# A latent attention loop: the norm of the values as a quadratic form, and a new order of exponentials, pieces and low parts

## The chip, the cores and the metric

The kernel runs on one core of one Trainium2 chip. The metric is the device time of one execution in microseconds (us). A core has five engines with queues of their own: TensorE (PE, its weight loads shown apart as PEld), VectorE (DVE), ScalarE (ACT), GpSimd (POOL) and SyncE (SP, which issues the DMAs). They meet only by semaphores.

## The reference

A two-layer model: an n-gram embedding, a retention layer, a mixture of experts, a plain attention and, last, a latent feed-forward layer. The change lies in the last one. With x of shape 2 x 1024 x 128, G = 8 groups, H = 16 heads in each, L = 100 latents:

```python
q = (xn @ Wq_w + Wq_b).reshape(b, s, G, H, DQK)
...
kc = jnp.einsum('bsd,bsl->bld', k, w).reshape(b, L, G, DQK)
vc = jnp.einsum('bsd,bsl->bld', v, w).reshape(b, L, G, DV)
qk = jnp.einsum('bsghd,blgd->bghsl', q, kc) * (1.0 / DQK ** 0.5)
att = jax.nn.softmax(qk, axis=-1)
z = jnp.einsum('bghsl,blgd->bsghd', att, vc).reshape(b, s, G * H * DV)
zn = _l2norm(z, G * H * DV) * wz_g1
h1 = jax.nn.silu(zn @ wz_w1 + wz_b1)
```

So each of 128 heads has its own softmax over 100 latents, z has 16384 columns, and one norm is taken over all of them.

## The kernel before

Four phases follow each other; the last, `latent`, begins at about 1190 us and has a preparation (up to 1262 us) and the latent loop. All matrices are kept as a rounded high part and a low part (`PARTS`), so that a product is three matmuls: high by high, high by low, low by high.

The loop works through 512 head steps: two batches, two halves of 512 tokens, 128 heads. Heads go in groups `q` of five (26 groups, the last of three heads); one group and one half is a block of five steps, head 0 to head 4, and a group of ten steps is called a period here. For a block, four tiles of 128 tokens get scores (`score(k)`: three matmuls of 500 columns into `ps_s`, two banks in turn), a maximum, exponentials, a sum and its reciprocal, and GpSimd writes the weighted `att` (`weight`). The last of five heads is also spread by ScalarE (`copy_last`) into 25 spare rows beside each of the other four, so that its product needs no step.

For a head step `n` TensorE turns four tiles into `ps_t` (`turn`, one bank); ScalarE casts them to the high part of `attT` (`high`), VectorE makes the low part (`low`); `add` (six matmuls, none for head 4) adds the head's share of h1 into `ps_h`; `reduce_heads` makes z of this head in `ps_z` with three matmuls against `vc`. ScalarE squares it, GpSimd adds the square into `zz` (`add_squares`). `turn(n + 1)` waits until `low(n)` has read `ps_t`. `attT` has two buffers.

The order on each engine is that of its Python loop over `n`. TensorE: scores of this step, a piece, `add(n)`, `turn(n + 1)`, `reduce_heads(n)`. The pieces are made for the group after: `make_wk` (scaled queries by keys) and three of `make_share` (values by output weights: two, two and one heads), each in a score bank that is free. ScalarE casts a piece ahead of the next tile (`high_wk`, `high_share`), VectorE makes its low part. Tables give the step of everything: `scored_at` (8, 7, 5, 4 steps ahead of the block), `wk_at`, `share_at`, `wq_at`, `vc_at`. Half of the tiles are `direct`: ScalarE takes the exponentials of each head from the bank with the maximum as bias; the other half is shifted by VectorE first (`shift`) and goes through one exponential.

VectorE's loop in step `n`: maximum and shift of the tile scored, low parts of a piece, sum and reciprocal of the tile before (`total`), `low(n + 1)`, and `mean_wq`, the mean of the query weights of a coming group.

## Time and profile before

| what | value |
|---|---|
| median of 3 runs | 2972.56 us (2964.77 to 2979.16) |
| profiled execution | 2968.72 us, span 2966.9 us |
| mean granted TensorE clock | 0.963 |
| PE, DVE, ACT, POOL busy over the span | 93%, 73%, 62%, 70% |
| latent loop | from about 1283 to 2943 us |

The busy shares are means over phases with different limits; what counts for this change is the stretch of the loop, which takes over half of the span. TensorE's clock is given as a share of 2.4 GHz, so 0.5 would be its lower level of 1.2 GHz for a whole stretch.

### The profile page before, as it was taken

The numbers are of one execution on the slowest core, as the hardware profiler recorded it, in microseconds if no ns is written. First come the engines' busy times: TensorE is split into PE (matmuls) and PEld (weight loads), VectorE is DVE, ScalarE is ACT, GpSimd is POOL, SyncE is SP. The second block draws the span as 40 slices with busy tenths as digits, with TensorE's granted clock in tenths as the row PEclk, the third lists the DMA queues.
The fourth block names the chain that finished last, engine by engine and source line by source line (L and its number), as shares of the span: only waits on it lengthen the run. The fifth ranks groups of instructions, "written<-read, shape, count | busy, mean of one in ns | idle before, by whom it ended". The sixth has DMA issues, their size and how long they took to land.

```text
span 2966.9 us, 45313 instructions
## 1 busy us (share of the span) xinstructions
PE 2768.7 (93%) x14694; PEld 2270.3 (77%) x14726; DVE 2163.0 (73%) x3811; ACT 1853.5 (62%) x4190; POOL 2063.1 (70%) x1502
## 2 busy tenths in 40 slices
PE   5799796969999999689999999999999999999998
PEld 3477575968888888578888888888887787788886
DVE  4799896357666776677777777777787877877775
ACT  2688684336666665256666666666666666666663
POOL 7699692017777777267777777777676777777773
PEclk8899997989999999799999999999999999999998
DMA  2222120000000000111011101111110010101100
GB/s 85 67 77 78 47 60 29 1 29 1 1 1 1 1 1 1 65 36 46 33 36 47 35 34 46 36 39 38 36 45 35 33 36 33 53 33 36 46 20 8
DMA packets 46855, 102.76 MB, mean 35 GB/s; under 512 B 10788, under 2 KB 24892, under 8 KB 45984
## 3 DMA queue, kind: packets, MB, share of 16 engines
q1 hardware_dynamic: 45088, 96.73, 9.9%
q0 software_dynamic: 1536, 3.15, 0.4%
q8 instruction: 121, 1.98, 0.3%
q14 instruction: 110, 0.90, 0.1%
HBM read 80.17 MB, written 1.05 MB: 27 GB/s over the span
## 4 chain that ended last, share of the span: by engine, by line
PE 49%; DVE 4%; issue 2%; ACT 1%; POOL 1%; POOLq 0%; ACTq 0%; DVEq 0%
PE lat_ps_h L2284 18%; PE lat_ps_z L2295 10%; PE lat_ps_s L2234 8%; PE lat_ps_t L2263 7%; PE lat_ps_s L2250 3%; PE lat_ps_s L2241 2%; DVE latm_attT L1919 1%; POOL lat_zz L1865 1%; DVE latm_top L1897 0%; DVE latm_tot L1911 0%; ACT latm_sc L2095 0%; DVE lat_wq_sum L1926 0%; DVE lat_wq_sum L1924 0%; DVE lat_share L1938 0%; ACT lat_share L2137 0%
## 5 line engine op out<-in xcount | busy, mean ns | idle before, releaser
L1852 POOL TENSOR_TENSOR latm_att<-latm_sc,latm_tot 128x500 f32<-128x500 f32 (+1 forms) x416 | 420.7, 1011 | 420.0 <-DVE latm_tot L1913 408.5
L2284 PE MATMUL lat_ps_h<-latm_attT,lat_share 125*128 125x512 f32 (+1 forms) x2472 | 674.7, 407 | 7.8 <-DVE latm_attT L1919 3.9
L1865 POOL TENSOR_TENSOR lat_zz<-lat_zz,lat_zsq 128x512 f32<-128x512 f32 x507 | 656.8, 1295 | 20.3 <-ACT lat_zsq L2123 12.8
L2116 ACT CAST latm_attT<-lat_ps_t 125x512 fp32r<-125x512 f32 (+1 forms) x512 | 301.4, 589 | 504.3 <-PE lat_ps_t L2263 504.3
L2284 PEld LDWEIGHTS lat_ps_h<-latm_attT,lat_share 125*128 125x128 f32 (+1 forms) x2472 | 465.0, 190 | 122.8 <-DVE latm_attT L1919 13.8
L1919 DVE TENSOR_TENSOR latm_attT<-lat_ps_t,latm_attT 125x512 fp32r<-125x512 f32 (+1 forms) x512 | 351.2, 686 | 215.3 <-ACT latm_attT L2116 214.5
L2295 PE MATMUL lat_ps_z<-latm_attT,lat_vc 100*128 100x512 f32 x1536 | 484.7, 424 | 0.0
L1055 POOL TENSOR_SCALAR mha_probs<-mha_probs,mha_inv 128x1024 f32<-128x1024 f32 x128 | 364.4, 2848 | 112.5 <-DVE mha_inv L1276 112.5
L2234 PE MATMUL lat_ps_s<-lat_wk,lat_xr 128*128 128x500 f32 (+1 forms) x1248 | 352.2, 391 | 11.3 <-PEq L97 4.8
L2263 PEld LDWEIGHTS lat_ps_t<-ident,latm_att 128*125 128x125 f32 (+1 forms) x2048 | 284.4, 175 | 64.3 <-POOL latm_att L1852 16.7
L372 POOL TENSOR_TENSOR ret_probs<-ret_probs,ret_shared 128x1024 f32<-128x1024 f32 x128 | 305.3, 2417 | 39.2 <-ACT ret_probs L580 39.2
L2123 ACT ACTIVATE lat_zsq<-lat_ps_z 128x512 f32<-128x512 f32 x512 | 311.3, 608 | 12.6 <-PE lat_ps_z L2295 4.5
L2263 PE MATMUL lat_ps_t<-ident,latm_att 128*125 128x128 f32 (+1 forms) x2048 | 314.8, 276 | 1.8 <-DVE latm_attT L1919 1.7
L1897 DVE TENSOR_REDUCE latm_top<-lat_ps_s 128x5 f32<-128x500 f32 (+1 forms) x416 | 277.6, 667 | 22.2 <-PE lat_ps_s L2234 5.0
L2234 PEld LDWEIGHTS lat_ps_s<-lat_wk,lat_xr 128*128 128x128 f32 x1248 | 235.9, 191 | 68.8 <-issue 7.4
L1911 DVE TENSOR_REDUCE latm_tot<-latm_sc 128x5 f32<-128x500 f32 (+1 forms) x416 | 272.4, 655 | 2.3 <-ACT latm_sc L2087 2.3
L2095 ACT ACTIVATE latm_sc<-lat_ps_s,latm_top 128x100 f32<-128x100 f32 x1024 | 264.0, 357 | 11.9 <-DVE latm_top L1897 11.9
L2295 PEld LDWEIGHTS lat_ps_z<-latm_attT,lat_vc 100*128 100x128 f32 x1536 | 251.8, 190 | 22.2
L1210 ACT CAST mha_probsT<-mha_psT 128x512 fp32r<-128x512 f32 x256 | 137.9, 590 | 155.6 <-PE mha_psT L1123 154.3
L1283 DVE TENSOR_TENSOR mha_probsT<-mha_psT,mha_probsT 128x512 fp32r<-128x512 f32 x256 | 164.6, 684 | 95.7 <-ACT mha_probsT L1210 95.7
L1107 PE MATMUL mha_psS<-mha_keys,mha_xr 128*128 128x512 f32 x768 | 209.1, 407 | 1.2 <-ACT mha_probs L1201 1.2
L1138 PE MATMUL mha_psO<-mha_probsT,mha_v 128*128 128x512 f32 x768 | 201.2, 398 | 0.2 <-issue 0.2
(371 smaller groups left out, 4829.2 us busy)
## 6 DMA issues: line engine op xcount, KB each, us to landing
lat_w_in<-in_w_fives SPq DMA_DIRECT2D x52, 640.0 KB, 4.2
lat_wq_in<-in_wq_fives SPq DMA_DIRECT2D x52, 320.0 KB, 2.9
ret_shared<-in_decay SPq DMA_DIRECT2D x16, 960.0 KB, 5.0
lat_share<-lat_share SPq DMA_DIRECT2D x200, 50.0 KB
ret_qk_head<-ret_qk_parts SPq DMA_DIRECT2D x256, 32.0 KB, 2.0
moe_w<-in_W SPq DMA_DIRECT2D x2, 1024.0 KB, 4.9
ret_xpos<-in_xpos_q SPq DMA_DIRECT2D x1, 1024.0 KB, 5.4
ret_xpos<-in_xpos_k SPq DMA_DIRECT2D x1, 1024.0 KB, 8.4
```

The lines of the kernel that those rows point to most:

```text
L372: nc.gpsimd.tensor_tensor(probs[:, k % 4].rearrange("p (j s) -> p j s", j=TB), probs[:, k % 4].rearrange("p (j s) -> p j s", j=TB), decay[ ...
L1055: nc.gpsimd.tensor_scalar(probs[:, step % 4], probs[:, step % 4], inv[:, step % TB:step % TB + 1], None, ALU.mult).then_inc(s["normed"], 1)
L1852: nc.gpsimd.tensor_tensor(att[:, k % SLOTS].rearrange("p (j l) -> p j l", j=QH)[:, 0:n, 0:L], sc[:, u, 0:n * L].rearrange("p (j l) -> p j ...
L1865: nc.gpsimd.tensor_tensor(dst, dst, zsq[:, n % 2], ALU.add).then_inc(s["zz_added"], 1)
L1897: e.tensor_reduce(top[:, k % 2, 0:n], src, AX.X, ALU.max, negate=True).then_inc(s["topped"], 1)
L1919: e.tensor_tensor(attT[0:w, n % 2, 1], ps_t[0:w, :], attT[0:w, n % 2, 0].bitcast(F32), ALU.subtract).then_inc(s["attT_ready"], 1)
L2116: e.copy(attT[0:w, n % 2, 0], ps_t[0:w, :]).then_inc(s["attT_high"], 1)
L2123: e.activation(zsq[:, n % 2], ps_z[:], ACT.Square).then_inc(s["squared"], 1)
L2234: mm = e.matmul(ps_s[:, k % 2, cols], xr[:, x_part, tile * P:(tile + 1) * P], wk[:, q % 2, w_part, cols], start=(i == 0), stop=(i == 2))
L2263: mm = e.transpose(ps_t[0:w, i * P:(i + 1) * P], att[:, (k + i) % SLOTS, j * ROWS:j * ROWS + w], ident[:])
L2284: mm = e.matmul(ps_h[:, f, c, :], share[0:w, q % 2, w_part, cols], attT[0:w, n % 2, a_part], start=(n % NS in (0, QH) and (a_part, w_part) ...
L2295: mm = e.matmul(ps_z[:], vc[:, v_part, group(q, j)], attT[0:L, n % 2, a_part], start=(i == 0), stop=(i == 2))
```

## The change

1. The norm no longer makes z. In the preparation the products of the values with themselves (`gram`, 100 x 100 for each group and batch) are made into `forms`; in the loop `reduce_heads` multiplies `forms` by `attT` with two matmuls instead of three, and VectorE's new `weigh` adds the column `linear` and multiplies by `attT`, which gives per latent what GpSimd adds up. ScalarE's `square` is gone. `weigh(n - 1)` stands in step `n` behind `low(n)`; `reduce_heads(n)` waits for it, and so does `high(n + 1)`.
2. All tiles are `direct`; for tiles at head 3 or head 4 the exponentials come one step later than the scores (`exped_at`).
3. In one tile of four ScalarE makes the sum too (`accum_out`), and VectorE only the reciprocal.
4. The third tile of a block is scored 6 instead of 5 steps ahead, pieces stand at other steps, always in the score bank that was not scored last, and behind `add`. Where the piece of the step before sits in the bank that is scored now, `add` goes ahead of the scores.
5. `low` is the first thing in VectorE's step, `mean_wq` the last of the step, and it is done for the first 26 groups only (kept in `wq_shift`).

```diff
-            direct = lambda k: k % 4 >= 2
-            summing = lambda k: False
+            direct = lambda k: True
+            summing = lambda k: k % 4 == 1
...
-                scored_at.append(first_step(q, c) - ((6, 6, 5, 4) if behind else (8, 7, 5, 4))[i])
+                scored_at.append(first_step(q, c) - ((6, 6, 5, 4) if behind else (8, 7, 6, 4))[i])
...
+            idle = lambda n: 0 <= n < K and full(steps[n][0]) and steps[n][2] == QH - 1
+            exped_at = [n + 1 if (idle(n) or idle(n + 1)) and k + 2 < KT and scored_at[k + 2] > n + 1 else n for k, n in enumerate(scored_at)]
...
-                    share_at[begins[q - 1] + ((1, 3) if q == FIVES - 1 else (3, 4, 8) if full(q - 1) else (1, 2, 4))[i]] = (q, i)
+                    share_at[begins[q - 1] + ((1, 3) if q == FIVES - 1 else (1, 2, 7) if full(q - 1) else (1, 2, 4))[i]] = (q, i)
...
+                def weigh(n):
+
+                    q, half, j = steps[n]
+                    mine = group(q, j)
+                    e.wait_ge(s["z_ready"], START + n + 1)
+                    if n >= 2:
+                        e.wait_ge(s["zz_added"], START + n - 1)
+                    e.scalar_tensor_tensor(zsq[0:L, n % 2], ps_z[0:L, :], linear[:, mine:mine + 1], attT[0:L, n % 2, 0].bitcast(F32),
+                                           ALU.add, ALU.mult).then_inc(s["z_weighed"], 1)
...
-                    e.wait_ge(s["squared"], START + n)
+                    e.wait_ge(s["z_weighed"], START + n)
                     e.wait_ge(s["attT_ready"], START + n + 1)
-                    for i, (v_part, a_part) in enumerate(PARTS):
-                        mm = e.matmul(ps_z[:], vc[:, v_part, group(q, j)], attT[0:L, n % 2, a_part], start=(i == 0), stop=(i == 2))
+                    for part in range(2):
+                        mm = e.matmul(ps_z[0:L, :], forms[:, part, group(q, j)], attT[0:L, n % 2, part], start=(part == 0), stop=(part == 1))
...
+                    behind = n - 1 in returned.get(n, ())
+                    if behind and 0 <= n < K:
+                        add(n)
+                    for made in returned.get(n, ()):
+                        free_spare(made)
                     for k in scored(n):
                         score(k)
...
+                    if not behind and 0 <= n < K:
+                        add(n)
```

On TensorE, in a period in mid-loop, the steps of heads 3, 4 and 0 before (L2234 scores, L2250 a share piece, L2284 `add`, L2263 `turn`, L2295 the norm, L2241 the wk piece):

```order
L2234 MATMUL lat_ps_s<-lat_wk,lat_xr 128x500 x3
L2250 MATMUL lat_ps_s<-lat_w_in,lat_vcg 100x256
L2284 MATMUL lat_ps_h<-latm_attT,lat_share 128x512 x6
L2263 MATMUL lat_ps_t<-ident,latm_att 100x128 x4
L2295 MATMUL lat_ps_z<-latm_attT,lat_vc 128x512 x3
L2241 MATMUL lat_ps_s<-lat_kcT,lat_wq 128x100 x5
L2263 MATMUL lat_ps_t<-ident,latm_att 125x128 x4
L2295 MATMUL lat_ps_z<-latm_attT,lat_vc 128x512 x3
L2234 MATMUL lat_ps_s<-lat_wk,lat_xr 128x500 x3
L2284 MATMUL lat_ps_h<-latm_attT,lat_share 128x512 x6
```

and the same heads in the changed kernel (L2278 scores, L2328 `add`, L2307 `turn`, L2339 the norm):

```order
L2339 MATMUL lat_ps_z<-latm_attT,lat_forms 100x512 x2
L2328 MATMUL lat_ps_h<-latm_attT,lat_share 128x512 x6
L2278 MATMUL lat_ps_s<-lat_wk,lat_xr 128x500 x3
L2307 MATMUL lat_ps_t<-ident,latm_att 100x128 x4
L2339 MATMUL lat_ps_z<-latm_attT,lat_forms 100x512 x2
L2278 MATMUL lat_ps_s<-lat_wk,lat_xr 128x500 x3
L2307 MATMUL lat_ps_t<-ident,latm_att 125x128 x4
L2339 MATMUL lat_ps_z<-latm_attT,lat_forms 100x512 x2
L2328 MATMUL lat_ps_h<-latm_attT,lat_share 128x512 x6
L2307 MATMUL lat_ps_t<-ident,latm_att 125x128 x4
L2339 MATMUL lat_ps_z<-latm_attT,lat_forms 100x512 x2
```

Before, scores or a piece stand between the norm and every `add`. Now the `add` of head 3 and of head 0 stands directly behind the norm, the scores of head 3 behind it, and head 0 has none.

On VectorE, from the low part of head 0 on, before (L1919 `low`, L1897 maximum, L1911 sum, L1913 reciprocal, L1938 low part of a share piece, L1924 and L1926 the mean of the query weights):

```order
L1938 TENSOR_TENSOR lat_share<-lat_ps_s,lat_share 100x512
L1919 TENSOR_TENSOR latm_attT<-lat_ps_t,latm_attT 125x512
L1897 TENSOR_REDUCE latm_top<-lat_ps_s 128x5
L1911 TENSOR_REDUCE latm_tot<-latm_sc 128x5
L1913 RECIPROCAL latm_tot<-latm_tot 128x5
L1919 TENSOR_TENSOR latm_attT<-lat_ps_t,latm_attT 125x512
L1924 TENSOR_REDUCE lat_wq_sum<-lat_wq 128x5
L1926 SCALAR_TENSOR_TENSOR lat_wq_sum<-lat_wq_sum,lat_bq 128x5
L1897 TENSOR_REDUCE latm_top<-lat_ps_s 128x5
```

and in the changed kernel, from the end of head 2 to the low part of head 0 (L1966 `low`, L1975 `weigh`, L1943 maximum, L1958 sum, L1960 reciprocal, L1981 and L1983 the mean, L1995 low part of a share piece):

```order
L1995 TENSOR_TENSOR lat_share<-lat_ps_s,lat_share 100x512
L1981 TENSOR_REDUCE lat_wq_sum<-lat_wq 128x5
L1983 SCALAR_TENSOR_TENSOR lat_wq_shift<-lat_wq_sum,lat_bq 128x5
L1966 TENSOR_TENSOR latm_attT<-lat_ps_t,latm_attT 125x512
L1975 SCALAR_TENSOR_TENSOR lat_zsq<-lat_ps_z,lat_linear,latm_attT 100x512
L1943 TENSOR_REDUCE latm_top<-lat_ps_s 128x5
L1966 TENSOR_TENSOR latm_attT<-lat_ps_t,latm_attT 100x512
L1975 SCALAR_TENSOR_TENSOR lat_zsq<-lat_ps_z,lat_linear,latm_attT 100x512
L1943 TENSOR_REDUCE latm_top<-lat_ps_s 128x5
L1958 TENSOR_REDUCE latm_tot<-latm_sc 128x5
L1960 RECIPROCAL latm_tot<-latm_tot 128x5
L1966 TENSOR_TENSOR latm_attT<-lat_ps_t,latm_attT 125x512
```

The mean was behind a low part and is now ahead of that of head 3; between the low parts of heads 4 (100 rows) and 0 there stood the low part of a piece, and now there are four operations.

## Rows read from the trace of the kernel before

**Rows 1.** Stretches: start:end, us, busy us (and count) of PE, PEld, DVE, ACT, POOL, granted clock, DMA share, GB/s

```profile
296.00:370.00 74.00, 56.55 (x309) 43.70 (x316) 62.66 (x74) 49.75 (x87) 51.51 (x21) 0.91 0.17 51
1600.00:1700.00 100.00, 100.00 (x516) 83.11 (x515) 76.46 (x141) 68.94 (x181) 77.03 (x69) 1.00 0.11 37
```

**Rows 2.** Chain that ended last, one period of the loop: start us, us, what

```profile
1530.22 1.09 PE lat_ps_s L2241 x10
...
1532.47 0.69 PE lat_ps_s L2234 x3
1533.16 1.40 PE lat_ps_h L2284 x6
1534.55 0.44 PE lat_ps_t L2263 x4
1534.99 0.70 PE lat_ps_z L2295 x3
...
1542.83 0.86 PE lat_ps_s L2250 x4
...
1558.77 0.43 PE lat_ps_s L2250 x2
...
1561.74 1.09 PE lat_ps_s L2241 x10
```

**Rows 3.** Timeline, a step without scores: start us, us, engine, line, operation [idle before]

```profile
2904.34 0.59 ACT L2116 CAST latm_attT<-lat_ps_t 100x512 fp32r<-100x512 f32 x1 [1.25 <-PE lat_ps_t L2263]
...
2904.96 0.69 DVE L1919 TENSOR_TENSOR latm_attT<-lat_ps_t,latm_attT 100x512 fp32r<-100x512 f32 x1 [0.80 <-ACT latm_attT L2116]
2904.98 1.22 PEld L2284 LDWEIGHTS lat_ps_h<-latm_attT,lat_share 100*128 100x128 f32 x6 [0.42 <-ACT latm_attT L2116]
...
2906.48 0.60 PE L2263 MATMUL lat_ps_t<-ident,latm_att 128*125 128x128 f32 x4
...
2907.12 0.59 ACT L2116 CAST latm_attT<-lat_ps_t 125x512 fp32r<-125x512 f32 x1 [1.35 <-PE lat_ps_t L2263]
```

**Rows 4.** Timeline, a step in which the low part is late

```profile
2152.59 0.67 DVE L1897 TENSOR_REDUCE latm_top<-lat_ps_s 128x5 f32<-128x500 f32 x1
...
2153.18 0.66 DVE L1911 TENSOR_REDUCE latm_tot<-latm_sc 128x5 f32<-128x500 f32 x1
...
2153.87 0.19 DVE L1913 RECIPROCAL latm_tot<-latm_tot 128x5 f32<-128x5 f32 x1
2153.98 0.65 DVE L1919 TENSOR_TENSOR latm_attT<-lat_ps_t,latm_attT 125x512 fp32r<-125x512 f32 x1
...
2154.68 0.74 PE L2284 MATMUL lat_ps_h<-latm_attT,lat_share 125*128 125x512 f32 x2 [0.26 <-DVE latm_attT L1919]
...
2155.90 0.59 ACT L2116 CAST latm_attT<-lat_ps_t 125x512 fp32r<-125x512 f32 x1 [0.57 <-PE lat_ps_t L2263]
```

**Rows 5.** Single lines of VectorE: ns min/median/max, first and last start, forms

```profile
L1257 DVE SCALAR_TENSOR_TENSOR mha_keys<-mha_psT,mha_bqk,mha_keys x30: 749/751/753, 671.4 to 1133.6; 128x512 fp32r<-128x512 f32 x30
L1924 DVE TENSOR_REDUCE lat_wq_sum<-lat_wq x51: 809/810/823, 1270.8 to 2862.4; 128x5 f32<-128x640 f32 x51
L1926 DVE SCALAR_TENSOR_TENSOR lat_wq_sum<-lat_wq_sum,lat_bq x51: 164/204/1045, 1271.6 to 2863.3; 128x5 f32<-128x5 f32 x51
```

**Rows 6.** ScalarE: two groups (busy us, mean ns, idle before), then two timeline rows

```profile
L2095 ACT ACTIVATE latm_sc<-lat_ps_s,latm_top 128x100 f32<-128x100 f32 x1024 | 264.0, 357 | 11.9 <-DVE latm_top L1897 11.9
...
L2106 ACT ACTIVATE latm_att<-latm_sc,latm_tot 128x100 f32<-128x100 f32 x400 | 160.2, 400 | 4.4 <-PE lat_ps_t L2263 3.9 <-DVE latm_tot L1913 0.6
...
2008.00 1.28 ACT L2095 ACTIVATE latm_sc<-lat_ps_s,latm_top 128x100 f32<-128x100 f32 x5
...
905.64 0.20 ACT L1201 ACTIVATION_READ_ACCUMULATOR mha_probs<-mha_psS,mha_negmax 128x1 f32 x1
```

**Rows 7.** VectorE in the preparation: one line (ns), and a timeline row

```profile
L1595 DVE TENSOR_TENSOR latw_w_tok<-lat_ps_z,latw_tk x1: 574/574/574, 1227.9 to 1227.9; 128x400 f32<-128x400 f32 x1
...
1256.62 2.42 DVE L1660 TENSOR_TENSOR lat_vc<-latw_hidT,lat_vc 100x1024 fp32r<-100x1024 f32 x2
```

More of the change, by code:

```diff
@@ L1666, in _ @@
                                     ALU.subtract).then_inc(s["share_ready"], 1)
+                for nth, i in enumerate(GRAMS):
+                    mine = fours(i)
+                    e.wait_ge(form_high, START + nth + 1)
+                    c.then(e.scalar_tensor_tensor(work[:, mine], gram_view(i), 2.0, forms[:, 1, mine].bitcast(F32), ALU.mult, ALU.subtract))
+                    c.then(e.tensor_tensor(work[:, mine], work[:, mine], four(halves[:, 1]), ALU.mult))
+                    e.wait_ge(upper_ready, START + nth + 1)
+                    e.tensor_tensor(forms[:, 0, mine], work[:, mine], upper[:, mine], ALU.add)
         with ExitStack() as late:
@@ L1762, in rooting, with spare_index, uses_spare @@
                 return done
+            def spare_index(n):
+                return (last_scored(n) + 1) % 2
             def spare_bank(n):
-                return ps_s[:, (last_scored(n) + (1 if scored(n) else 0)) % 2]
-            def free_from(n):
-                return n + 1 if scored(n) else n + 2
+                return ps_s[:, spare_index(n)]
+            def uses_spare(n):
+                return n in wk_at or n in share_at or any(b == 0 for stage in ("norm", "wide", "power", "result") for i, b, c in due(n, stage))
+            taken = [m for m in range(-LEAD, scored_at[KT - 1] + 1) if uses_spare(m)]
+            scores_of = [[scored_at[k] for k in range(u, KT, 2)] for u in range(2)]
+            spare_of = {m: spare_index(m) for m in taken}
+            returned = {}
+            for m in taken:
+                later = [x for x in scores_of[spare_of[m]] if x > m] + [x for x in taken if x > m and spare_of[x] == spare_of[m]]
+                returned.setdefault(min(later + [scored_at[KT - 1] + 1]), []).append(m)
             def side(n, b, c):
@@ L2030, in finish @@
                                            ).then_inc(s["res_out"], 1)
-                for n in range(-LEAD, END):
-                    for k in scored(n)[:-1]:
+                for n in range(-LEAD, END + 1):
+                    if 0 <= n < K:
+                        low(n)
+                    if 1 <= n <= K:
+                        weigh(n - 1)
+                    for i, b, half in due(n - 1, "norm"):
+                        if b == 1:
+                            keep_norm(i, half, side(n - 1, b, half))
+                    for i, step in rooting(n - 1, "root"):
+                        root_of_norm(i, *units[i], step)
+                    for i, b, half in due(n - 1, "scale"):
+                        if b == 1:
+                            scale_h(i, half, side(n - 1, b, half))
+                    for i, b, half in due(n - 1, "gate"):
+                        gate(i, half)
+                    for i, b, half in due(n - 1, "power"):
+                        if b == 1:
+                            keep_power(i, half, side(n - 1, b, half))
+                    for i, step in rooting(n - 1, "power_root"):
+                        root_of_power(i, units[i][1], step)
+                    for i, b, half in due(n - 1, "out"):
+                        finish(i, b, half)
+                    for k in scored(n):
                         shift(k)
-                        total(k - 1)
-                    for k in scored(n)[-1:]:
-                        shift(k)
+                    for k in finished(n):
+                        total(k)
                     if n in wk_at:
@@ L2052, in _ @@
                         project(i, half, result_bank(n, b, half))
-                    for k in finished(n)[-1:]:
-                        total(k)
-                    if 0 <= n + 1 < K:
-                        low(n + 1)
-                    if n - 2 in wq_at:
+                    if n - 2 in wq_at and wq_at[n - 2] < NQ:
                         mean_wq(wq_at[n - 2])
@@ L2375, in _ @@
                     if n <= scored_at[KT - 1]:
-                        if any(due(n, stage) for stage in ("norm", "wide", "power", "result")):
-                            free_scores(last_scored(n) - (1 if scored(n) else 0))
                         tail(n)
-                    if 0 <= n < K:
-                        add(n)
                     if 0 <= n + 1 < K:
@@ L2464, in layout @@
     a["bk"], a["bv_cols"] = f["L1_ffn_Wkv_b"].reshape(2, G, D).transpose(0, 2, 1)
[L2465 removed]
+    above = np.triu(np.ones((L, L), np.float32), 1)
+    a["halves"] = np.stack([above + 0.5 * np.eye(L, dtype=np.float32), above.T], axis=1)
     a["aw1_b"], a["aw2"], a["aw2_b"] = f["L1_ffn_aw1_b"].reshape(L, 1), f["L1_ffn_aw2_w"], f["L1_ffn_aw2_b"].reshape(L, 1)
```

186 lines of the change are left out of this document (88 added, 98 removed).

## The prediction

> **What bounds the kernel now.** I read the busy times by stretch first [rows 1]: in the latent loop (about 1283 to 2915 us) TensorE has no idle time at a granted clock of 1.00, VectorE is busy for 76%, ScalarE 69%, GpSimd 77%. A busy share alone doesn't say that matmuls are the limit, so I read next the chain of work that ended last [rows 2]: it runs through TensorE alone, one group of matmuls directly behind the other, so every matmul taken out there would shorten the loop, as long as nothing else becomes late. One period (ten head steps, five heads by two halves) is the distance between two groups of L2241: 1530.22 to 1561.74, 31.5 us. There are about 51 periods (512 steps). The price of each group is in the same rows: scores 0.69, `add` (six matmuls on ps_h) 1.40, `turn` (four transposes) 0.44, the three matmuls of the norm 0.70, a wk piece 1.09, a share piece of two heads 0.86, of one 0.43.
>
> The third reading is what a step costs when nothing stands between norm and `add`. Near the end, where scores run out, there is such a step [rows 3]: the cast of the turned tile starts at 2904.34, `add` can begin only at 2904.98 (TensorE idle for 0.42 before it), `turn` ends at 2907.08, and the next cast starts at 2907.12. This round trip, cast to `add` to `turn` to cast, is 2.78 us, whatever the norm matmuls cost, for they lie inside its wait. In an ordinary step before the change the scores stand in front of `add` and cover the cast: the step is 0.69 + 1.40 + 0.44 + 0.70 = 3.23, above 2.78. So the slack over the round trip is only 0.45 us per step.
>
> **The change, part by part.**
>
> Norm as a quadratic form: one of three matmuls of 0.233 us (0.70 by three) leaves each step, 0.70 becomes 0.47. Over ten steps 2.33, over 512 steps 119 us, if TensorE stays the bound; its work in a period would be 29.2. ScalarE's square goes, and VectorE gets `weigh`, one operation with two tensor inputs and a column. The nearest row is the same operation from PSUM at 128x512: 0.75 in every one of 30 [rows 5]; I take 0.75.
>
> Order on TensorE: `add` now comes ahead of the scores in the steps of heads 2 and 3 (four of ten in a period), because the piece made one step earlier occupies the bank that these scores want. At head 0 there are no scores any more (third tile moved from 5 to 6 steps ahead). In these six steps `add` stands directly behind the norm, as in [rows 3], and whatever follows `add` before `turn` is added to the round trip:
> head 2: 2.78 + 0.69 + piece (0.43 or 0.86) = 3.90 and 4.33; head 3: 2.78 + 0.69 = 3.47, twice. Where a piece's own cast precedes the tile's on ScalarE I add 0.05.
> Head 1 keeps the scores in front: 0.47 + 0.69 + 1.40 + 0.44 + piece (1.09 or 0.86) = 4.09 and 3.86, plus 0.05 each.
>
> Heads 4 and 0 depend on VectorE. Head 4 has scores but no `add`; its low part must end before the next `turn`. Behind that low part VectorE now has in order: `weigh`, maximum, total, reciprocal, then the low part of head 0. By [rows 4]: low 0.65, `weigh` 0.67 (0.75 less an overlap of some 0.08, an estimate from maximum 0.67 long but 0.59 apart from the total), maximum 0.59, total 0.69, reciprocal 0.11: 2.71 from low part to low part. From cast to low part 0.62 [rows 3]; from the end of a late low part to the next cast 1.27 (2154.63 to 2155.90 [rows 4], last two matmuls and `turn`). So from the cast of head 4 to that of head 1: 0.62 + 2.71 + 0.65 + 1.27 = 5.25. TensorE alone would need 0.47 + 0.69 + 0.44 + 0.47 + 1.40 + 0.44 = 3.91. If VectorE cost nothing, the bound is one cast, low part and transposes (2.02, below) and one round trip: 4.8.
>
> Sum on ScalarE (second tile of four): it falls into the same place, between the casts of heads 0 and 1. Five exponentials without a sum take 1.28; one alone 0.357; reading an accumulator takes 0.20 [rows 6]. So five with it cost 5 x 0.46 to 5 x 0.56, 2.3 to 2.8; I take 2.5. In front stands the cast of head 0 (0.59 [rows 3], starting 0.62 + 0.65 + 0.75 = 2.02 behind that of head 4, where 0.75 is an estimate from the 0.60 of `turn` [rows 3] plus its start), behind them the copy of the fifth head (0.40 [rows 6]); so the cast of head 1 can start at 5.3 to 5.8. I take 5.3 for both engines together.
>
> Period after: head 1 8.05, head 2 8.28, head 3 6.94, heads 4 and 0 twice 5.3: 33.9, that is 2.4 more than 31.5; by 51 periods +122 us. The moved total on VectorE (0.69) and the dropped shifts (two in four tiles) relieve it, but it waits in just this place. All exponentials by head cost ScalarE 1.28 instead of 0.62 for two tiles; this lies beside other work, since the bank is wanted two steps later.
>
> Means of the query weights: only for the first 26 groups now, which saves VectorE work in the second half that is on no path. But in the first half they stand at head 2, before the low part of head 3 (before: behind it). A sum of 0.81 and an operation of 0.20 (median; 1.05 at worst) [rows 5] make that low part late by about 1.1; by the 1.27 behind it, that is 0.9 to 1.7 on the step, I take 1.05, 25 times: +26 us. If it were covered, 0.
> Here the range of the second operation comes from its rows. The Trainium skill, "SBUF — State Buffer" (section on the two separate sides), says that VectorE with two SBUF inputs and a GpSimd operation that reads SBUF lock each other out for a whole instruction; 0.164 to 1.045 us for one and the same form agrees. By it alone each of the 25 could cost the upper value, +43.
>
> Preparation: instead of the value products VectorE gets for each of four groups five chained and later three more operations on 100x400; the nearest full one is 0.57 [rows 7], the small ones some 0.17. 4 x (5 x 0.57 + 3 x 0.17 + gaps) is about 14; what goes is 2.42 [rows 7] and about 3 for the products. +9, and since exponentials hold the score banks longer in the lead-in, +3: 12, bounds 0 to 20.
>
> Sum against the profiled execution (2968.7; span 2966.9): 2968.7 + 122 + 26 + 12 = 3129. The median of the runs is 3.9 above it, their spread is 14; 3130.
>
> **The rivals.**
> *TensorE stays the bound.* If the casts were ready in all steps, only the work counts: 2968.7 - 119 + 12 = 2862, faster. For it: 100% busy in [rows 1] and a chain without any other engine. Against it: [rows 3] shows the wait of 0.42 with three norm matmuls still in place, so the third was worth nothing there; and six steps of ten now have that form. It needs a round trip under 2.31. Chance 0.11.
> *The gain and the waits cancel.* If the low part of head 0 were never late and the round trip were shorter by 0.2 than its row, the period is 31.5 to 31.8 and the time within 15 us of before. Chance 0.06.
> *The clock falls.* Waits of about half a microsecond now come six times in a period. Where TensorE was busy for 56.6 of 74 us, the granted clock was 0.91 [rows 1], that is, part of the time at 1.2 instead of 2.4 GHz. With 0.91 in the loop about a tenth of its 29.2 us per period runs at half speed, +3.1, by 51 +158: 3290. Against it: the wait in [rows 3] didn't slow the matmuls behind it. Chance 0.07. The Trainium skill, "TensorE: Matmul & The Clock Gate" (section on a second failure mode, cycling through PSUM banks), states that frequent small idle times between groups of matmuls can let the gate swing; no row here shows it inside this loop.
> *The waits are smaller.* No part of VectorE's queue and no mean is late: 4.8 twice, period 32.8, +66 us, 3035. It is the lower end of the forecast; the upper one is 5.8 twice (34.9, +173), means +43 and preparation +20: 3205.
>
> **How the numbers follow.** Forecast with its two ends 0.76, clock 0.07, even 0.06, faster 0.11. The likeliest is 3130. The range goes from 2990, just above the even case, to 3230, a little over the upper end, and leaves out faster, even and most of the clock case. About 0.5% (15 us) is what a measurement of this kernel can tell from no change: faster 0.11, same 0.06, slower 0.83.
>
> **What would show it.** In the trace of the changed kernel: the distance between two groups of wk (31.5 before) should be 33.9 in the second half and about 35 in the first; TensorE should wait for the cast at heads 0, 2 and 3 some 0.45 each time, and at head 0 for the low part instead; the step of head 3 should be 3.47 from cast to cast; the norm group 0.47. I am wrong if TensorE shows no idle time in the loop, if the low part of head 0 starts within 0.7 us of its cast, or if `add` begins less than 0.6 behind the start of its cast.

## The result and the profile after

The changed kernel takes 3151.15 us (median; 3144.88 to 3157.04) where the kernel before takes 2973.22 (2964.77 to 2979.16): a ratio of 1.0605, with a 95% interval from 1.0587 to 1.0623. It is slower by 178 us. The prediction was 3130, in a range from 2990 to 3230. The profiled execution has a span of 3154.3 us against 2966.9, so 187 us are to be found in the traces.

Stretches of the loop after, in the first and in the second half (columns as in [rows 1]):

```profile
1600.00:1700.00 100.00, 90.61 (x436) 66.47 (x436) 76.21 (x138) 57.21 (x207) 68.51 (x61) 1.00 0.10 35
2700.00:2800.00 100.00, 91.75 (x451) 67.77 (x449) 74.61 (x143) 57.97 (x207) 67.55 (x59) 1.00 0.12 41
```

Before, TensorE had no idle time in the loop [rows 1]. Now it is idle for 8 to 9% at a full clock, and no other engine is busier than 76%. So no engine's work alone is the bound: they wait for each other. The table of waits names for whom (1302 to 3080 us; columns: us in total, times, longest us; L2328 is `add`, L2172 the cast, L1966 the low part):

```profile
PEld lat_ps_h L2328 <- ACT latm_attT L2172: 143.2, 205, 1.5
PEld lat_ps_h L2328 <- DVE latm_attT L1966: 103.6, 168, 4.2
...
PE lat_ps_h L2328 <- ACT latm_attT L2172: 67.0, 304, 1.0
...
PE lat_ps_h L2328 <- DVE latm_attT L1966: 50.1, 42, 3.8
```

All four lines are about `add`: it waits for the cast and for the low part of the tile that was just turned. A weight load can wait while the matmuls ahead of it still run (0.72 against 0.26 on the matmuls in the step that follows), so the idle time of the matmuls themselves is in the two PE lines, 117 us. A single step shows it, head 3 in the second half (timeline, columns as in [rows 3]):

```profile
2773.55 0.59 ACT L2172 CAST latm_attT<-lat_ps_t 125x512 fp32r<-125x512 f32 x1
...
2774.19 1.22 PEld L2328 LDWEIGHTS lat_ps_h<-latm_attT,lat_share 125*128 125x128 f32 x6 [0.72 <-ACT latm_attT L2172]
...
2775.68 0.84 PE L2278 MATMUL lat_ps_s<-lat_wk,lat_xr 128*128 128x500 f32 x3
...
2776.36 0.60 PE L2307 MATMUL lat_ps_t<-ident,latm_att 128*100 128x128 f32 x4
...
2776.99 0.59 ACT L2172 CAST latm_attT<-lat_ps_t 100x512 fp32r<-100x512 f32 x1 [1.40 <-PE lat_ps_t L2307]
```

From the start of the cast to that of `add` it takes 0.64, as in [rows 3]; then come `add`, scores and `turn`, and the next cast is 3.44 behind the first. The same picture for heads 4, 0 and 1, with VectorE's queue in between (L1975 weighs, L1943 is the maximum, L1958 the sum, L1960 the reciprocal):

```profile
2776.99 0.59 ACT L2172 CAST latm_attT<-lat_ps_t 100x512 fp32r<-100x512 f32 x1 [1.40 <-PE lat_ps_t L2307]
...
2777.61 0.69 DVE L1966 TENSOR_TENSOR latm_attT<-lat_ps_t,latm_attT 100x512 fp32r<-100x512 f32 x1 [0.38 <-ACT latm_attT L2172]
...
2778.22 0.74 DVE L1975 SCALAR_TENSOR_TENSOR lat_zsq<-lat_ps_z,lat_linear,latm_attT 100x512 f32<-100x512 f32 x1
...
2778.88 0.67 DVE L1943 TENSOR_REDUCE latm_top<-lat_ps_s 128x5 f32<-128x500 f32 x1
...
2779.16 0.59 ACT L2172 CAST latm_attT<-lat_ps_t 125x512 fp32r<-125x512 f32 x1 [1.58 <-PE lat_ps_t L2307]
...
2779.47 0.66 DVE L1958 TENSOR_REDUCE latm_tot<-latm_sc 128x5 f32<-128x500 f32 x1
...
2780.27 0.65 DVE L1966 TENSOR_TENSOR latm_attT<-lat_ps_t,latm_attT 125x512 fp32r<-125x512 f32 x1
...
2780.97 0.30 PEld L2328 LDWEIGHTS lat_ps_h<-latm_attT,lat_share 125*128 125x128 f32 x2 [0.34 <-DVE latm_attT L1966]
...
2782.18 0.59 ACT L2172 CAST latm_attT<-lat_ps_t 125x512 fp32r<-125x512 f32 x1 [0.52 <-PE lat_ps_t L2307]
```

The low part of head 0 starts 1.11 behind its cast instead of 0.62, because four operations of VectorE stand ahead of it; the last two matmuls of `add` wait 0.34 for it. From the cast of head 4 to that of head 1 pass 5.19 us.

In the first half the mean of the query weights comes on top. Head 3 in one of its periods (L1981 and L1983 are the mean, L1911 is GpSimd's adding of the norm):

```profile
1705.27 1.20 PE L2328 MATMUL lat_ps_h<-latm_attT,lat_share 125*128 125x512 f32 x4 [0.26 <-ACT latm_attT L2172]
...
1705.37 0.81 DVE L1981 TENSOR_REDUCE lat_wq_sum<-lat_wq 128x5 f32<-128x640 f32 x1
...
1705.83 1.27 POOL L1911 TENSOR_TENSOR lat_zz<-lat_zz,lat_zsq 100x512 f32<-100x512 f32 x1
...
1706.22 0.90 DVE L1983 SCALAR_TENSOR_TENSOR lat_wq_shift<-lat_wq_sum,lat_bq 128x5 f32<-128x5 f32 x1
...
1707.04 0.68 DVE L1966 TENSOR_TENSOR latm_attT<-lat_ps_t,latm_attT 125x512 fp32r<-125x512 f32 x1
...
1707.77 0.99 PE L2328 MATMUL lat_ps_h<-latm_attT,lat_share 125*128 125x512 f32 x2 [1.30 <-DVE latm_attT L1966]
...
1709.81 1.05 PE L2307 MATMUL lat_ps_t<-ident,latm_att 128*100 128x128 f32 x4
```

Three things are to be seen. L1983, on 128x5 elements, takes 0.90 and ends when GpSimd's L1911 ends (1707.12 and 1707.10). The low part is late by the whole mean, and TensorE's matmuls wait 1.30. And the matmuls behind that wait run at half speed: two of `add` in 0.99, `turn` in 1.05 instead of 0.60. The wait stands in 24 of the first 25 periods (1.30 to 1.33 each), the half speed behind it in only eight of them; this is one of the eight.

Where the 187 us lie, from the starts of all 512 casts in both traces, which give the length of each period of ten steps (in parentheses that of most):

| part | before | after | difference |
|---|---|---|---|
| start to the first cast | 1280.2 | 1302.3 | 22.1 |
| first 25 periods | 787.3 (31.50 each) | 888.1 (35.12; the first 37.5, eight 36.1 to 36.6) | 100.8 |
| next 16, beside which the first batch's tail runs | 541.6 | 586.6 | 45.0 |
| next 9 | 286.4 (31.50; the last 34.4) | 302.6 (33.54; the last 34.2) | 16.2 |
| last 12 steps to the end | 71.3 | 74.7 | 3.4 |

Of the 22.1 the changed preparation has 9.4 (from the first matmul on the keys to the first scores 17.8 before, 27.1 after) and the lead-in to the first cast 4.7. The remaining 8.0 arise in the stages that the change doesn't touch: their last matmuls end between 1183 and 1198 us in the traces of this study, with the old preparation as with the new, so I take this for spread and not for an effect.

### The profile page after: what moved, and what is told of

The parts are those of the page before. It is cut to its first block, busy times and chain, and to the rows that moved or that the text cites. A ratio compares the mean times of both kernels' runs of the same rounds, so it can differ in the third digit from the quotient of the medians.

```text
span 3154.3 us, 45468 instructions
## 1 busy us (share of the span) xinstructions
PE 2792.7 (89%) x14266; PEld 2147.1 (68%) x14298; DVE 2260.0 (72%) x3984; ACT 1782.7 (57%) x5008; POOL 2068.4 (66%) x1510
## 3 DMA queue, kind: packets, MB, share of 16 engines
HBM read 79.84 MB, written 1.05 MB: 26 GB/s over the span
## 4 chain that ended last, share of the span: by engine, by line
PE 38%; ACT 7%; DVE 7%; issue 6%; POOL 2%; ACTq 0%; POOLq 0%; DVEq 0%
PE lat_ps_h L2328 19%; PE lat_ps_s L2278 7%; ACT latm_attT L2172 6%; PE lat_ps_t L2307 5%; PE lat_ps_s L2294 3%; DVE latm_attT L1966 3%; PE lat_ps_s L2285 2%; PE lat_ps_z L2339 1%; POOL lat_zz L1911 1%; DVE latm_top L1943 1%; DVE latm_tot L1958 1%; DVE lat_wq_sum L1981 1%; DVE lat_share L1995 1%; DVE lat_zsq L1975 0%; POOL latm_att L1898 0%
## 5 line engine op out<-in xcount | busy, mean ns | idle before, releaser
L2328 PE MATMUL lat_ps_h<-latm_attT,lat_share 125*128 125x512 f32 (+1 forms) x2472 | 706.5, 416 | 120.5 <-ACT latm_attT L2172 70.3
L1911 POOL TENSOR_TENSOR lat_zz<-lat_zz,lat_zsq 100x512 f32<-100x512 f32 x507 | 652.8, 1287 | 57.7 <-DVE lat_zsq L1975 46.8
L2328 PEld LDWEIGHTS lat_ps_h<-latm_attT,lat_share 125*128 125x128 f32 (+1 forms) x2472 | 431.9, 190 | 379.1 <-ACT latm_attT L2172 143.8
L2151 ACT ACTIVATE latm_sc<-lat_ps_s,latm_top 128x100 f32<-128x100 f32 x2048 | 567.7, 361 | 13.6 <-DVE latm_top L1943 13.6
L2172 ACT CAST latm_attT<-lat_ps_t 125x512 fp32r<-125x512 f32 (+1 forms) x512 | 301.2, 588 | 456.6 <-PE lat_ps_t L2307 448.8
L1966 DVE TENSOR_TENSOR latm_attT<-lat_ps_t,latm_attT 125x512 fp32r<-125x512 f32 (+1 forms) x512 | 347.6, 679 | 164.1 <-ACT latm_attT L2172 163.8
L1943 DVE TENSOR_REDUCE latm_top<-lat_ps_s 128x5 f32<-128x500 f32 (+1 forms) x416 | 277.0, 666 | 206.4 <-PE lat_ps_s L2278 205.4
L1975 DVE SCALAR_TENSOR_TENSOR lat_zsq<-lat_ps_z,lat_linear,latm_attT 100x512 f32<-100x512 f32 x512 | 379.7, 742 | 2.4 <-POOL lat_zz L1911 1.6
L2278 PE MATMUL lat_ps_s<-lat_wk,lat_xr 128*128 128x500 f32 (+1 forms) x1248 | 360.0, 399 | 20.7 <-PEq L97 9.7
L2339 PE MATMUL lat_ps_z<-latm_attT,lat_forms 100*100 100x512 f32 x1024 | 368.5, 441 | 1.5 <-DVE lat_zsq L1975 1.5
L2307 PEld LDWEIGHTS lat_ps_t<-ident,latm_att 128*125 128x125 f32 (+1 forms) x2048 | 283.5, 177 | 110.2 <-issue 74.1
L2307 PE MATMUL lat_ps_t<-ident,latm_att 128*125 128x128 f32 (+1 forms) x2048 | 322.6, 281 | 32.7 <-DVE latm_attT L1966 32.7
L2278 PEld LDWEIGHTS lat_ps_s<-lat_wk,lat_xr 128*128 128x128 f32 x1248 | 242.2, 196 | 84.8 <-issue 12.7
L2186 ACT CAST lat_share<-lat_ps_s 100x512 fp32r<-100x512 f32 (+1 forms) x151 | 77.7, 514 | 243.3 <-PE lat_ps_s L2294 243.3
L1958 DVE TENSOR_REDUCE latm_tot<-latm_sc 128x5 f32<-128x500 f32 (+1 forms) x312 | 204.5, 656 | 8.4 <-ACT latm_sc L2151 8.3
```

The source lines that it names most:

```text
L1911: nc.gpsimd.tensor_tensor(dst, dst, zsq[0:L, n % 2], ALU.add).then_inc(s["zz_added"], 1)
L1943: e.tensor_reduce(top[:, k % 2, 0:n], src, AX.X, ALU.max, negate=True).then_inc(s["topped"], 1)
L1966: e.tensor_tensor(attT[0:w, n % 2, 1], ps_t[0:w, :], attT[0:w, n % 2, 0].bitcast(F32), ALU.subtract).then_inc(s["attT_ready"], 1)
L1975: e.scalar_tensor_tensor(zsq[0:L, n % 2], ps_z[0:L, :], linear[:, mine:mine + 1], attT[0:L, n % 2, 0].bitcast(F32), ALU.add, ALU.mult).the ...
L2151: bend = e.activation(sc[:, k % 3, mine], ps_s[:, k % 2, mine], ACT.Exp, bias=top[:, k % 2, j:j + 1], accum_out=tot[:, k % 3, j:j + 1] if ...
L2172: e.copy(attT[0:w, n % 2, 0], ps_t[0:w, :]).then_inc(s["attT_high"], 1)
```

## The experiments

The theory (waiting): six of ten steps have nothing between norm and `add`, so the way from cast to `add` to `turn` to cast bounds them, the mean makes head 3 late in the first half, and VectorE's queue makes head 0 late. The rivals: TensorE's matmuls are still what counts; or the weighing that VectorE got is the cause, and the order is not.

**The mean behind the low part.**

```diff
                     if 1 <= n <= K:
                         weigh(n - 1)
+                    if n - 3 in wq_at and wq_at[n - 3] < NQ:
+                        mean_wq(wq_at[n - 3])
...
-                    if n - 2 in wq_at and wq_at[n - 2] < NQ:
-                        mean_wq(wq_at[n - 2])
```

> The changed kernel, with the mean of the query weights (two operations of VectorE, 25 times in the first half) one place later: behind the low part of head 3 and the weighing of head 2, ahead of the maximum of head 3. Theory: in the trace after, a period of the first half is 35.13 us and one of the second 33.53; the whole difference of 1.6 is the mean ahead of the low part, so 25 x 1.6 = 40 us go: 3151 - 40 = 3111. If the spells of half-speed TensorE in nine of the first-half periods (about 1.3 each) come from these waits too, another 12: 3099. Rival: the first half is slower for another reason (GpSimd scales and centres the query weights there, and the DMAs load them in both halves): no change, 3151 within 10. Third: the mean merely makes the maximum of head 3 and the low part of head 4 late instead: 3125 to 3145.

Measured: 3109.49 us, ratio to before 1.0457 (1.0437 to 1.0477), 42 less than the changed kernel. A period of the first half falls from 35.12 to 33.89, and behind the first period, which holds the end of the lead-in, none has more than 33.93: 25 x 1.23 = 31, and about 10 for the eight long periods. The theory's sum is right, its parts are not quite: 0.35 per period stay, for the mean makes the low part of head 4 late at its new place (the step of head 4 is 2.52 instead of 2.17), as the third expectation said. Stretches from 1300 to 2100 us with the mean granted clock, the changed kernel first, then this one:

```profile
1300.00:2100.00 800.00, 727.19 (x3405) 532.57 (x3405) 598.83 (x1076) 455.05 (x1620) 543.11 (x477) 0.98 0.10 34
```

```profile
1300.00:2100.00 800.00, 744.53 (x3574) 551.17 (x3574) 629.04 (x1128) 474.79 (x1688) 569.57 (x499) 1.00 0.10 35
```

The half-speed stretches of these periods went with the long wait, although the short waits of `add` for the casts of heads 0, 2 and 3 (0.16 to 0.26 on TensorE's matmuls) are all still there.

**A third norm matmul put back.**

```diff
+                    e.matmul(ps_z[0:L, :], forms[:, 0, group(q, j)], attT[0:L, n % 2, 0], start=True, stop=True)
                     for part in range(2):
```

> The changed kernel with a third matmul put back into the norm: the first of the two is done twice, the second time from zero, so the sum is the same and TensorE has its 0.233 us per step again. Theory (cast to add to turn to cast bounds the steps of heads 0, 2 and 3): the third matmul lies inside the wait for the cast there, and beside VectorE's queue at head 4, and only head 1 with the scores in front of add pays: 2 x 0.233 x 51 = 24 us, at most double: 3175 (3160 to 3200); the period goes from 33.5 to 34.0. Rival (TensorE's matmuls are the bound): 512 x 0.233 = 119 us more, 3270.

Measured: 3161.97 us, ratio 1.0630 (1.0607 to 1.0653), 11 more than the changed kernel. The intervals of the two overlap, but the periods tell them apart: that of the second half is 34.00 instead of 33.54, that of the first 35.59 instead of 35.12. This is two times 0.233: step by step (medians of the second half), the two of head 1 grow by 0.23 each, and no other changes by more than 0.01. At heads 2 and 3 the wait for the cast is shorter by just the third matmul, as in this step of head 3 (timeline): the weight load of `add` waits 0.49 here, 0.72 in the changed kernel.

```profile
2849.85 0.59 ACT L2172 CAST latm_attT<-lat_ps_t 125x512 fp32r<-125x512 f32 x1
...
2850.49 1.23 PEld L2328 LDWEIGHTS lat_ps_h<-latm_attT,lat_share 125*128 125x128 f32 x6 [0.49 <-ACT latm_attT L2172]
```

The 24 us expected became 11, since the eight long periods of the first half are gone here too (about 10 us). The long wait behind the mean is not gone: it stands at 1.31 (median), and still the granted clock doesn't fall between the lead-in and the end of the first half. So that wait alone is not what makes the clock fall. TensorE's matmuls are not the bound; eight of ten matmuls that the change saved are saved inside a wait.

**The kernel before with two norm matmuls.**

```diff
-                    for i, (v_part, a_part) in enumerate(PARTS):
-                        mm = e.matmul(..., start=(i == 0), stop=(i == 2))
+                    for i, (v_part, a_part) in enumerate(((0, 0), (0, 1))):
+                        mm = e.matmul(..., start=(i == 0), stop=(i == 1))
```

> The kernel before with two norm matmuls instead of three (the product of the values' low part is left out), everything else as it was, so the scores or a piece stand ahead of add. Theory: with scores in front TensorE is the bound and has 0.45 us of slack over the round trip in a step, so all of 512 x 0.233 = 119 us goes: 2973 - 119 = 2854, the period 31.5 becomes 29.2. Rival: other waits of before are nearly as late (VectorE's maximum and sum, ScalarE's square), and they take over: 2900 to 2973, the period 30 to 31.5.

Measured: 2879.09 us, ratio 0.9690 (0.9668 to 0.9712): 94 of 119 us. The period is 29.50, not 29.17. Eight of its steps are shorter by 0.23 to 0.27; the two of head 4, which have no `add`, by 0.00 and 0.06, and take 2.2 us here, before and in the changed kernel. In one of them the weight loads of `turn` wait for the tile that GpSimd weights (27.7 us in 49 times). In the old order the saved matmul is worth nearly all that it costs:

```profile
1600.00:1700.00 100.00, 99.52 (x514) 82.62 (x513) 80.68 (x150) 72.57 (x191) 82.54 (x73) 1.00 0.11 37
```

**The changed kernel with the pieces first.** `add` goes behind scores and pieces in every step; the tables of steps stay as changed.

```diff
-                    behind = n - 1 in returned.get(n, ())
-                    if behind and 0 <= n < K:
-                        add(n)
...
-                    if not behind and 0 <= n < K:
-                        add(n)
...
                     if n <= scored_at[KT - 1]:
                         tail(n)
+                    if 0 <= n < K:
+                        add(n)
```

> The changed kernel with TensorE's order of the kernel before: in each step scores, then piece, then add, then turn, then norm; add never goes ahead of the scores. Theory: at heads 2 and 3 scores or piece cover the cast again, by about 0.47 us in each of four steps of a period: 4 x 0.47 x 51 = 96 us less: 3055; the step of head 3 goes from 3.46 to 3.0. At heads 4 and 0 nothing changes (5.2 together). Rival: the scores now wait for the low part of the piece in their bank, which add ahead of them hid, and this wait takes the place of the one for the cast: 3130 to 3170, and TensorE's idle time stands before the scores.

Measured: 3203.15 us, ratio 1.0771 (1.0750 to 1.0791): 52 more, not 96 less. The step of head 3, which has no piece, came out as expected: 2.97 between the casts of the next fence. But in four steps of a period a piece now stands ahead of `add` (three share pieces and the wk piece) and must wait there, as this one of head 2:

```profile
2765.79 0.84 PE L2278 MATMUL lat_ps_s<-lat_wk,lat_xr 128*128 128x500 f32 x3
...
2767.34 1.11 PE L2294 MATMUL lat_ps_s<-lat_w_in,lat_vcg 128*100 128x256 f32 x4 [0.71 <-ACT latm_sc L2151]
...
2770.33 0.59 ACT L2172 CAST latm_attT<-lat_ps_t 125x512 fp32r<-125x512 f32 x1 [1.25 <-PE lat_ps_t L2307]
...
2773.30 0.59 ACT L2172 CAST latm_attT<-lat_ps_t 100x512 fp32r<-100x512 f32 x1 [0.94 <-PE lat_ps_t L2307]
```

It waits 0.7 for the exponentials of the tile in its bank (L2151), which by head last 1.29 and stand behind the cast on ScalarE. So a wait did take the place of the one removed, as the rival said, but another one than it named: not for the low part of the piece. The four steps with a piece became 4.4 to 5.1 (3.9 to 4.4 in the changed kernel). So only the step of head 3 shows what the place of `add` is worth by itself, 0.47. In the kernel before, half of the tiles are freed by VectorE's shift instead; that its pieces don't wait for this reason is argued from the code, not tried.

**The norm alone.** The kernel before, its order, tables, shifts and sums, with the new norm; the edit is shown against the changed kernel, whose order it takes back.

```diff
-            direct = lambda k: True
-            summing = lambda k: k % 4 == 1
+            direct = lambda k: k % 4 >= 2
+            summing = lambda k: False
...
+                        low(n + 1)
+                    if 0 <= n < K:
+                        weigh(n)
```

> The kernel before with the new norm alone (products in the preparation, two matmuls, weighing on VectorE right behind the low part, the mean for 26 groups); the order on TensorE, the tables of steps, the exponentials and the sums stay as before. Theory: the order was what cost the time, so TensorE's work (29.5 us per period with two norm matmuls in the run of before) is no longer hidden from the cast; but VectorE now has the weighing beside all sums and shifts: its 24.1 us per period before (0.765 of 31.5) plus ten times 0.67 is 30.8 in the first half, and 1.0 less in the second, more than TensorE's 29.5. So VectorE bounds: 2879 + 9 + 25 x 1.3 + 26 x 0.3 = 2928, up to 3010 if it also waits. Rival (the weighing on VectorE is the cause of the loss in the changed kernel, not the order): 3080 or more. Third: VectorE's queue is hidden: 2890.

Measured: 2965.54 us, ratio 0.9980 (0.9965 to 0.9995); periods 31.35 and 30.80. VectorE is now busy for 94% and TensorE no longer for all of the time:

```profile
1600.00:1700.00 100.00, 96.93 (x487) 76.58 (x485) 94.10 (x174) 56.52 (x152) 77.54 (x69) 1.00 0.11 37
```

That it is VectorE which eats up what TensorE saves is shown by the next run, which takes four sums per period off VectorE. So the weighing costs something, but it isn't what makes the changed kernel slow.

**The norm, and two sums of four by ScalarE.** As the last, with one line changed:

```diff
-            summing = lambda k: False
+            summing = lambda k: direct(k)
```

> As the run with the norm alone, and ScalarE also makes the sums of the two tiles of four whose exponentials it does by head anyway. Theory: VectorE loses four sums of 0.69 per period, 30.8 becomes 28.0, under TensorE's 29.5, and the period is 29.5 again: 2879 + 9 = 2888 (2880 to 2925), faster than both kernels. ScalarE gets 4 x 0.32 = 1.3 per period and loses ten squares. Rival: VectorE at 95% of the period is late for the low part again and again: 2930 to 2980.

Measured: 2920.42 us, ratio 0.9833 (0.9811 to 0.9856): 1.7% faster than the kernel before, clear of the noise, and faster than the changed one. The period is 30.1, TensorE is busy for 99% and VectorE for 90%:

```profile
1600.00:1700.00 100.00, 98.97 (x507) 80.34 (x505) 90.10 (x167) 63.28 (x225) 80.33 (x72) 1.00 0.10 37
```

**The sum of a tile one step earlier**, on top of the mean behind the low part.

```diff
-            finished = lambda n: [k - 1 for k in exping(n) if k > 0] + [KT - 1] * (n == exped_at[KT - 1] + 1)
+            finished = lambda n: [k for k in range(KT) if exped_at[k] + 1 == n]
```

> The run with the mean behind the low part (3109), and the sum and reciprocal of a tile stand in the step behind its exponentials, not behind those of the next tile: the sum of the first tile moves from head 4 to head 3. Theory (VectorE's queue between the low parts of heads 4 and 0 sets the two steps): 0.80 us less in this queue, so the two steps go from 5.2 to the bound of the casts, 4.8 to 4.95: 0.25 to 0.4 twice per period, 25 to 40 us less: 3070 to 3085. Rival: ScalarE's sum or the casts set these two steps: 3109 within 8. Third: at head 3 the sum makes the low part of head 4 late: 3120 or more.

Measured: 3151.14 us, ratio 1.0618 (1.0592 to 1.0643), 42 more than without it. The casts of heads 4, 0 and 1:

```profile
2871.67 0.59 ACT L2172 CAST latm_attT<-lat_ps_t 100x512 fp32r<-100x512 f32 x1 [1.40 <-PE lat_ps_t L2307]
...
2874.14 0.58 ACT L2172 CAST latm_attT<-lat_ps_t 125x512 fp32r<-125x512 f32 x1 [1.01 <-PE lat_ps_t L2307]
...
2876.99 0.59 ACT L2172 CAST latm_attT<-lat_ps_t 125x512 fp32r<-125x512 f32 x1 [0.62 <-PE lat_ps_t L2307]
```

From head 0 to head 1 it is 2.85 now (3.02 without the edit), close to the bare round trip of 2.78. But from head 4 to head 0 it is 2.47 (2.17): the sum now makes the low part of head 4 late. The mechanism of the third expectation is there, but in the steady periods the two effects nearly cancel (33.77; 33.89 and 33.54 without the edit). In the traces the 16 periods beside the first batch's tail are 41 us longer than without the edit, the rest a little shorter. In these periods TensorE's `add` waits 36.9 us for the low part, 18.5 without the edit (18 times each), and the granted clock is 0.95 instead of 0.98: 58 us at the lower level instead of 20, which can cost at most half of the difference, 19 us. Why the low part comes so late just there wasn't followed further.

**All sums back on VectorE**, in the changed kernel: `summing = lambda k: False`.

> The changed kernel with all sums on VectorE again (none by ScalarE). Theory: ScalarE's five exponentials with sums (1.6 us in the trace after, not the 2.5 of the prediction) end before the next cast is due, and VectorE has 0.7 us of room at head 0, where no maximum stands: no change, 3151 within 10. Rival 1 (ScalarE's sum sets the step from head 0 to head 1, as the prediction put it): 0.3 twice per period, 30 us less, 3120. Rival 2 (VectorE has no room): 0.7 twice per period, 70 us more, 3220.

Measured: 3149.63 us, ratio 1.0598 (1.0575 to 1.0622): no change. The sum on ScalarE neither costs nor brings anything in this order.

**The order alone.** The kernel before, its norm with three matmuls and ScalarE's square, in the changed order:

```diff
-            direct = lambda k: k % 4 >= 2
+            direct = lambda k: True
...
+                    behind = n - 1 in returned.get(n, ())
+                    if behind and 0 <= n < K:
+                        add(n)
...
                     for k in exping(n):
                         exponentials(k)
                     if 0 <= n < K:
                         square(n)
```

> The other half of the change: the kernel before with its own norm (three matmuls, ScalarE's square) and the changed order: tables of steps, add ahead of the scores, all exponentials by head, one sum in four on ScalarE, the low part first; the mean stands behind the low part of head 3, as in the run of 3109. Theory (no filler between norm and add): the casts at heads 2 and 3 are as far apart as in the changed kernel (3.90, 4.38, 3.46 twice), for the third norm matmul lies inside the wait; head 1 costs 4.09 and 3.86 plus 0.23 each; heads 4 and 0, without the weighing in VectorE's queue, 2.02 + 2.85 = 4.87 twice. Sum 33.4 against 31.5 before: 1.9 x 51 = 97 us: 3070 (3050 to 3110). Rival (the weighing is what makes the changed kernel slow): 2970 to 2990. Third (ScalarE, with square, casts and exponentials by head, is the bound): 10 x (0.59 + 0.61) + 8 x 1.28 + 8 x 0.40 = 25.4 per period and less than 31.5, so not expected; it would show as casts that begin late without a wait for TensorE.

Measured: 3114.74 us, ratio 1.0470 (1.0434 to 1.0506); periods of 34.12 in both halves. The casts of heads 3, 4, 0, 1 and 2:

```profile
2899.42 0.59 ACT L2129 CAST latm_attT<-lat_ps_t 125x512 fp32r<-125x512 f32 x1
...
2902.88 0.59 ACT L2129 CAST latm_attT<-lat_ps_t 100x512 fp32r<-100x512 f32 x1 [0.93 <-PE lat_ps_t L2273]
...
2905.05 0.59 ACT L2129 CAST latm_attT<-lat_ps_t 125x512 fp32r<-125x512 f32 x1 [0.88 <-PE lat_ps_t L2273]
...
2907.89 0.62 ACT L2129 CAST latm_attT<-lat_ps_t 125x512 fp32r<-125x512 f32 x1
...
2912.45 0.59 ACT L2129 CAST latm_attT<-lat_ps_t 125x512 fp32r<-125x512 f32 x1
```

The step of head 2, just before, is 4.36, and that of head 3 is 3.46 with three matmuls in the norm, as it is with two in the changed kernel. Heads 4 and 0 take 2.17 and 2.84 (expected 4.87 together), head 1 takes 4.56 here and 4.35 in the other half (expected 4.32 and 4.09). At the beginning of head 1's step, and of no other, TensorE's norm waits for ScalarE's square (L2136), which stands behind five exponentials with sums:

```profile
2907.14 0.62 ACT L2136 ACTIVATE lat_zsq<-lat_ps_z 128x512 f32<-128x512 f32 x1
...
2907.81 0.53 PEld L2305 LDWEIGHTS lat_ps_z<-latm_attT,lat_vc 100*128 100x128 f32 x3 [0.16 <-ACT lat_zsq L2136]
```

So the third expectation is true for one step of five, though by another sign than it named: it is not the cast that begins late but the norm. That is why it became 3115 and not 3070. The main point holds without the norm: the order, as a whole, costs 142 us on its own. The new norm in this order with the mean out of the way (3109) brings just 5 us of 119, which is within the spread of the two, or 14 without its longer preparation.

## Why the prediction was right

**The round trip** was right, and it was the step on which all rested. The step of head 3 was forecast at 3.47 and takes 3.46 (medians of the second half); head 2 was 3.90 and 4.38, and takes 3.89 and 4.37; head 1 was 4.14 and 3.91, and takes 4.11 and 3.89. The wait for the cast was forecast at some 0.45; at heads 2 and 3 it is 0.67 to 0.72 on the weight loads of `add` and 0.21 to 0.26 on its matmuls. That a wait of a step without scores [rows 3] foretells the steps of another order was an argument in the prediction; the third matmul that costs nothing in those steps, and the order alone that costs 142 us, show it.

**Heads 4 and 0** were forecast at 5.3 and take 5.2. VectorE's part was right: 2.66 from low part to low part, 2.71 in the sum from [rows 4]. ScalarE's part was mis-sized: five exponentials with their sums take 1.61 (2779.64 to 2781.25), not 2.5. The two durations of [rows 6] overlap: the read of the accumulator starts 0.24 behind its exponential of 0.35, and a pair takes 0.32:

```profile
2779.64 0.35 ACT L2151 ACTIVATE latm_sc<-lat_ps_s,latm_top 128x100 f32<-128x100 f32 x1
...
2779.88 0.20 ACT L2151 ACTIVATION_READ_ACCUMULATOR latm_sc<-lat_ps_s,latm_top 128x1 f32 x1
...
2779.98 0.34 ACT L2151 ACTIVATE latm_sc<-lat_ps_s,latm_top 128x100 f32<-128x100 f32 x1
...
2781.25 0.40 ACT L2162 ACTIVATE latm_att<-latm_sc,latm_tot 128x100 f32<-128x100 f32 x1
```

This term sets nothing, as the run with all sums back on VectorE shows, so the result didn't suffer; without it the forecast would have been 5.25 from VectorE alone.

The period is thus 33.54 in the second half, forecast 33.9: 2.03 more than before, by 51 about 104 us where the sum had 122. Most of the difference is 5.3 against 5.19, twice per period.

**The mean** was the worst sized term. The prediction took 0.20 for the second operation, the median of [rows 5], and its own upper value, 1.05, only for the range. All 25 of them after (columns as in [rows 5]):

```profile
L1983 DVE SCALAR_TENSOR_TENSOR lat_wq_shift<-lat_wq_sum,lat_bq x25: 164/907/912, 1288.3 to 2135.5; 128x5 f32<-128x5 f32 x25
```

At its new place 24 of the 25 meet GpSimd's adding of the norm and take 0.90 or 0.91; the first, in the lead-in with no adding beside it, takes 0.164. A period of the first half is 1.58 longer than one of the second, 25 x 1.58 = 40 us instead of 26. The distribution of before belonged to another place in the step, where the adding beside it was all but done: in 37 of 51 cases it ended within 0.2 us of the start of this operation. Its range covers that of after, its median is far off. The Trainium skill, "SBUF — State Buffer" (section on the two separate sides), says that VectorE with two SBUF inputs and a GpSimd operation that reads SBUF exclude each other for a whole instruction; the trace agrees: in those 24 cases the two operations end within 0.03 of each other. The 43 us that the prediction worked out by that rule were nearer than its own 26.

**Preparation and lead-in** were 9 and 3, and are 9.4 and 4.7.

**What the sum left out**: the eight long periods (about 10 us), some 12 us in the 16 periods beside the first batch's tail (45.0 against 16 x 2.03 = 32.5), and 8.0 of spread ahead of the change. Too much for the order, 18, and too little for the mean, 14, nearly cancel, which is luck. What was left out makes the profiled execution 27 us longer than its sum, and the median 21 us longer than the forecast.

**The rivals.** TensorE as the bound falls with the third matmul: 0.47 per period, not 2.33. The clock rival had a slip in its price (a tenth of 29.2 is 2.9 and not 3.1, about 150 us and not 158), and it didn't come true. The clock did fall, but not by the short waits, which stand in every period of the run with the mean moved, whose first half has 1.00 behind the lead-in. In the first half of the changed kernel it fell in eight periods, for about 10 us, each time behind the wait of 1.3 us (on TensorE's weight loads 1.74) that the mean made; 16 of those waits passed without a fall, and with the third matmul put back all of them did. From 1260 us to the end the granted clock is 0.97 against 0.99 before: 112 us at the lower level against 45, with 20 of the difference in the lead-in, 27 in the first half, 10 beside the tail and 9 at the end. Half of the difference, 33 us, is the most that it can have cost. The Trainium skill, "TensorE: Matmul & The Clock Gate" (section on a second failure mode), warns of frequent small idle times between groups of matmuls; no run here shows that for waits of 0.26 us by themselves.

What stays open: most of the 12 us beside the first batch's tail (the lower clock, 20 us there against 10 before, can explain 5 of them); why an earlier sum makes just these periods longer; why the clock falls behind some of the long waits and not behind others; and, but for head 3, which part of the new order costs how much, since the run with the pieces first brought in a wait of its own and the order alone was timed only as a whole.

## What to carry to other kernels

Before work is taken off the busiest engine, measure the round trip that the work covers (here cast, `add`, `turn`: 2.78 us) and take out only what lies above it; what stands between a producer and its consumer on a busy engine is cover, and moving it away can cost as much as it hides. If an edit has two parts, time each alone: here the one part was worth 1.7% with one line of rebalancing, and the other cost 4.7%. A duration that varies by a factor of five or six, as the mean's second operation did, depends on its neighbours, so price it at the place where it will stand and not by its median.

## What was not expected of the hardware

ScalarE's exponential with a sum is two instructions, but a pair takes 0.32 us at 128x100 where the two alone show 0.35 and 0.20. And a single wait of TensorE of 1.3 us (1.74 on its weight loads) was followed, in eight of 24 periods, by about 3 us at half speed (the two matmuls of `add` and `turn` above). With one more matmul in each step the same wait was followed by no such fall in any of 24, and in the first half no fall was seen behind the waits of 0.26 us alone.
